# Masked cross-attentions: per-head weight products formed on chip, inverted sums spread by two DMAs

**Profiler page.** How to read it: one execution, slowest core, us unless ns; L and a number is a source line. 1 busy time by engine, 2 the same in 40 slices (tenths; PEclk the granted TensorE clock), 3 DMA queues, 4 the chain that set the end, 5 groups by cost and what they waited for, 6 DMA issues and landing times. The chain is left out here.

```text
span 3449.0 us, 34408 instructions
## 1 busy us (share of the span) xinstructions
PE 2934.5 (85%) x10305; PEld 1458.9 (42%) x10306; DVE 2316.0 (67%) x3735; ACT 1689.9 (49%) x3381; POOL 1176.4 (34%) x992
## 2 busy tenths in 40 slices
PE   7999999998898989999942267888876699999897
PEld 3344444443555654444431132333334444444564
DVE  4688888889166537888567647777776368886143
ACT  2556665565243226666420236666652156665243
POOL 0023333336100004666533004655571036666002
PEclk9999999999899999999976579999987899999998
DMA  2100000000150011010010100000001211100401
GB/s 107 37 0 20 20 20 20 20 11 1 51 141 1 1 70 50 30 39 30 1 63 12 39 10 20 11 10 11 1 1 44 83 40 39 39 30 1 113 1 44
DMA packets 73481, 110.48 MB, mean 32 GB/s; under 512 B 15792, under 2 KB 61776, under 8 KB 71888
## 3 DMA queue, kind: packets, MB, share of 16 engines
q1 hardware_dynamic: 73296, 108.29, 9.7%
HBM read 107.23 MB, written 1.05 MB: 31 GB/s over the span
## 5 line engine op out<-in xcount | busy, mean ns | idle before, releaser
L810 POOL TENSOR_TENSOR acc<-acc,probs 128x512 f32<-128x512 f32 (+2 forms) x768 | 982.8, 1280 | 764.1 <-ACT probs L629 731.3
L529 PE MATMUL psum<-probs,ctx_rows 128*128 128x512 f32 (+1 forms) x1248 | 633.7, 594 | 17.4 <-ACT probs L629 7.7
L512 PE MATMUL psum<-QT,ctxT 128*128 128x512 f32 (+1 forms) x1248 | 634.1, 594 | 4.5 <-ACT ksq L583 2.7
L710 DVE TENSOR_TENSOR probs<-probs,psum 128x512 f32<-128x512 f32 (+2 forms) x832 | 558.3, 675 | 7.2 <-PE psum L553 7.0
L648 ACT COPY probs<-psum 128x512 f32<-128x512 f32 (+2 forms) x624 | 362.9, 582 | 204.6 <-PE psum L512 201.1
L466 PE MATMUL psum<-wk_sb,ctxT 128*128 128x512 f32 (+1 forms) x832 | 389.6, 596 | 10.5 <-ACT ksq L583 9.3
L529 PEld LDWEIGHTS psum<-probs,ctx_rows 128*128 128x128 f32 (+1 forms) x1248 | 233.8, 190 | 320.9 <-issue 283.6
L733 DVE SCALAR_TENSOR_TENSOR top<-psum,hidden,top 128x512 f32<-128x512 f32 (+1 forms) x384 | 287.5, 749 | 121.7 <-ACT probs L648 118.8
L583 ACT ACTIVATE ksq<-psum 128x1024 f32<-128x1024 f32 (+1 forms) x208 | 212.7, 1023 | 284.9 <-PE psum L466 277.3
L629 ACT ACTIVATE probs<-probs,hidden 128x512 f32<-128x512 f32 (+1 forms) x416 | 299.0, 723 | 56.7 <-DVE probs L710 54.7
L807 POOL COPY acc<-probs 128x512 f32<-128x512 f32 x64 | 39.2, 613 | 840.6 <-ACT probs L629 840.6
(11 more groups left out here) (440 smaller groups left out, 3910.7 us busy)
## 6 DMA issues: line engine op xcount, KB each, us to landing
ctx_rows<-in_ctx_rows SPq DMA_DIRECT2D x24, 832.0 KB, 4.5
ctxT<-in_ctx_T SPq DMA_DIRECT2D x24, 800.5 KB, 5.2
ctxT<-in_ctx_T SPq DMA_DIRECT2D x8, 792.5 KB, 4.4
wq_sb<-in_L_xattn_Wq SPq DMA_DIRECT2D x3, 2048.0 KB, 7.5
wo_sb<-in_L_xattn_Wo SPq DMA_DIRECT2D x3, 2048.0 KB, 9.4
wd<-in_L_ffn_wd SPq DMA_DIRECT2D x1, 3072.0 KB, 11.7
w_q<-in_L_attn_w_aq SPq DMA_DIRECT2D x8, 256.0 KB, 3.1
w_o<-in_L_attn_w_ao SPq DMA_DIRECT2D x1, 2048.0 KB, 10.3
```

The source lines that it names most:

```text
L512: nc.tensor.matmul(M.bank[i % BANKS][0:m, :], key, M.QT[:, s, HG * (g % U):HG * (g % U + 1), :], start=True, stop=True).then_inc(S["scored ...
L529: last = nc.tensor.matmul(M.bank[V_BANKS[g % len(V_BANKS)]], rows[0:m, s % 2, t, :], probs[0:m, j % RING, :], start=t == 0, stop=t == NT - 1)
L710: nc.vector.tensor_tensor(x, x, M.bank[M_BANKS[g % len(M_BANKS)]][0:m, :], ALU.subtract).then_inc(S["shifted"], 1)
L810: nc.gpsimd.tensor_tensor(a, a, x, ALU.add).then_inc(S["summed"], 1)
```

**Old kernel.**

- median of 3 runs: 3456.58 us (3451.17 to 3458.02)
- profiled execution: 3450.75 us, span 3449.0 us
- mean granted TensorE clock: 0.928 of full speed
- TensorE busy: 2934.5 us (85% of the span)
- VectorE, ScalarE, GpSimd busy: 67%, 49%, 34%
- DMA, `wq_sb` load, 2048 KB, issue to landing: 7.5 us
- DMA, `ctx_rows` load, 832 KB, issue to landing: 4.5 us
- DMA, `w_q` load, 256 KB, issue to landing: 3.1 us

**Task.**

```python
q = y @ Wq                                   # (8, 64, 16*128)
k, v = ctx @ Wk, ctx @ Wv                    # kv_heads <= 16, shared among heads
p = softmax(where(mask, q_h @ k_h.T / sqrt(128), -inf))
x = x + concat_h(p_h @ v_h) @ Wo             # Wo: (16*128, 256)
# per head: q_h k_h^T = y (Wq_h Wk_h^T) ctx^T ; (p_h ctx) (Wv_h Wo_h)
```

**Patch.** For each head, `Wq_h Wk_h^T` (256 by 128) and `Wv_h Wo_h` (128 by 256) are formed on chip, in PSUM banks 2 to 7, by TensorE inside the layer norm's stage, ahead of its transposes, and copied out by ScalarE between the square root and the copy of the transposes. Their four weight arrays are loaded one sublayer earlier, before `ffn_L0` and before the loads of `ffn_L2`. `head_queries` then has two matmuls and one copy per head, with copies split between ScalarE and VectorE over four banks; the output has four matmuls per token tile and head and no copy, and its additions to `x` follow each token tile. The query tile is laid out by head. The inverted sums of a group go by a DMA of 2 KB to memory and back by a DMA that spreads them over 128 partitions (256 KB), in place of four transposes; the division comes two tile steps later.

```diff
-def head_queries(nc, M, A, Wq, WkT, kv_heads, source): ...
+class FoldedWeights:
+    def __init__(...):
+        for sem, dst, src in ((0, self.wkT, A[layer + "_WkT"]), (0, self.wqT, A[layer + "_WqT"]), (1, self.wvT, A[layer + "_WvT"]),
+                              (1, self.wo, A[layer + "_Wo"].rearrange("(h p) m -> p h m", p=P))):
+            nc.sync.dma_start(dst[:, :, :], src).then_inc(self.arrived[sem], 16)
+    def multiply(self, pe, S):
...
+            if n < len(self.items):
+                for j in range(4):
+                    last = nc.tensor.matmul(self.bank(n)[:, j * P:(j + 1) * P], self.wqT[:, h + j, k * P:(k + 1) * P],
+                                            self.wkT[:, (h + j) * self.kv // HEADS, :], start=True, stop=True)
+            else:
...
+                for j in range(2):
+                    last = nc.tensor.matmul(self.bank(n)[:, j * DIM:(j + 1) * DIM], self.wvT[:, (h + j) * self.kv // HEADS, :],
+                                            self.wo[:, h + j, :], start=True, stop=True)
+def head_queries(nc, M, F, source):
+    layernorm(nc, M, F)
...
+                for k in range(KD):
+                    last = nc.tensor.matmul(M.bank[2 + h % RING], F.qk[:, k, h, :], M.XNT[:, k, :], start=k == 0, stop=k == KD - 1)
@@ layernorm, block.tensor
+                if fold:
+                    fold.multiply(pe, S)
                 for t in range(TILES):
                     pe.wait_ge(S["ln_ready"], t + 1)
@@ context_columns
+            DIVIDE = 6 if kind == "mask" else 4
+                def spread_rest(g):
+                    sp.wait_ge(S["rest_ready"], g + 1)
...
+                    sp.dma_start(beside[g % 2], rest[:, g % 2, :]).then_inc(S["rest_stored"], 16)
+                    sp.wait_ge(S["rest_stored"], 16 * (g + 1))
+                    sp.dma_start(inverse[:, g % 2, :], beside[g % 2].rearrange("p b -> (p b)").unsqueeze(0).broadcast_to([P, N])).then_inc(S["rest_loaded"], 16)
...
-                    if g is not None:
+                    if g is not None and kind != "mask":
                         pe.wait_ge(S["rest_ready"], g + 1)
...
+                            dve.wait_ge(S["rest_loaded"], 16 * (g + 1))
...
+                            nc.vector.tensor_tensor(x, x, inverse[:, g % 2, :].rearrange("p (e q b) -> p b e q", b=4, e=2),
+                                                    ALU.mult).then_inc(S["divided"], 1)
+def folded_heads_out(nc, M, F, by_head):
+            for t in range(TILES):
+                for h in range(HEADS):
+                    last = nc.tensor.matmul(M.bank[t][:, 0:DIM], by_head[:, h, t * P:(t + 1) * P], F.vo[:, h, :], start=h == 0,
+                                            stop=h == HEADS - 1)
@@ attention_and_experts_L0, ffn_L2
         attention_L0(nc, M, A, W.issue)
+        M.folded = FoldedWeights(nc, M, A, "L1_xattn")
         ffn_L0(nc, M, A, W)
...
 def ffn_L2(nc, M, A):
+    M.folded = FoldedWeights(nc, M, A, "L3_xattn")
```

More of the change, by code:

```diff
@@ L102, in refine, with layernorm @@
     step(nc.vector.tensor_tensor(y, y, t, ALU.mult))
-def layernorm(nc, M, residual_in=None):
+def layernorm(nc, M, fold=None):
     with ExitStack() as ctx:
@@ L111, in layernorm @@
         var = ctx.enter_context(nc.sbuf_tensor(unique("ln_var"), [P, 2, TILES], F32))
-        with stage(nc, "ln_step", "ln_var", "ln_root", "ln_ready", "ln_turned") as (block, S):
+        with stage(nc, "ln_step", "ln_var", "ln_root", "ln_ready", "ln_turned", "folded", "fold_kept") as (block, S):
             @block.vector
@@ L142, in _ @@
                 nc.scalar.sqrt(rstd[:, :], var[:, 0, :]).then_inc(S["ln_root"], 1)
+                if fold:
+                    fold.keep(act, S)
                 act.wait_ge(S["ln_turned"], 1)
@@ L145, in _ @@
                     nc.scalar.copy(M.XNT[:, k, :], M.bank[k][:, :])
[L152 to L200, removed]
@@ new lines, with __init__, sb, bank @@
+class FoldedWeights:
+    BANKS = 6
+    def __init__(self, nc, M, A, layer):
+        self.nc, self.M = nc, M
+        self.kv = A[layer + "_Wk"].shape[1] // HD
+        self.stack, self.raw, self.semaphores = ExitStack(), ExitStack(), ExitStack()
+        def sb(name, shape, where):
+            return where.enter_context(nc.sbuf_tensor(unique(name), shape, F32, side="right"))
+        self.qk, self.vo = sb("w_qk", [P, KD, HEADS, CDIM], self.stack), sb("w_vo", [P, HEADS, DIM], self.stack)
+        self.wqT, self.wkT = sb("wqT", [P, HEADS, DIM], self.raw), sb("wkT", [P, self.kv, CDIM], self.raw)
+        self.wvT, self.wo = sb("wvT", [P, self.kv, CDIM], self.raw), sb("wo", [P, HEADS, DIM], self.raw)
+        self.arrived = [self.semaphores.enter_context(nc.semaphore(unique("fold_in"))) for _ in range(2)]
+        for sem, dst, src in ((0, self.wkT, A[layer + "_WkT"]), (0, self.wqT, A[layer + "_WqT"]), (1, self.wvT, A[layer + "_WvT"]),
+                              (1, self.wo, A[layer + "_Wo"].rearrange("(h p) m -> p h m", p=P))):
+            nc.sync.dma_start(dst[:, :, :], src).then_inc(self.arrived[sem], 16)
+        self.items = [(k, h) for k in range(KD) for h in range(0, HEADS, 4)]
+        self.count = len(self.items) + HEADS // 2
+    def bank(self, n):
+        return self.M.bank[2 + n % self.BANKS]
+    def multiply(self, pe, S):
+        nc = self.nc
+        for n in range(self.count):
+            if n >= self.BANKS:
+                pe.wait_ge(S["fold_kept"], n - self.BANKS + 1)
+            if n == 0:
+                pe.wait_ge(self.arrived[0], 32)
+            if n < len(self.items):
+                k, h = self.items[n]
+                for j in range(4):
+                    last = nc.tensor.matmul(self.bank(n)[:, j * P:(j + 1) * P], self.wqT[:, h + j, k * P:(k + 1) * P],
+                                            self.wkT[:, (h + j) * self.kv // HEADS, :], start=True, stop=True)
+            else:
+                h = 2 * (n - len(self.items))
+                if h == 0:
+                    pe.wait_ge(self.arrived[1], 32)
+                for j in range(2):
+                    last = nc.tensor.matmul(self.bank(n)[:, j * DIM:(j + 1) * DIM], self.wvT[:, (h + j) * self.kv // HEADS, :],
+                                            self.wo[:, h + j, :], start=True, stop=True)
+            last.then_inc(S["folded"], 1)
+    def keep(self, act, S):
+        for n in range(self.count):
+            act.wait_ge(S["folded"], n + 1)
+            if n < len(self.items):
+                k, h = self.items[n]
+                dst = self.qk[:, k, h:h + 4, :].rearrange("p h c -> p (h c)")
+            else:
+                h = 2 * (n - len(self.items))
+                dst = self.vo[:, h:h + 2, :].rearrange("p h m -> p (h m)")
+            self.nc.scalar.copy(dst, self.bank(n)).then_inc(S["fold_kept"], 1)
+    def folded(self):
+        for sem in self.arrived:
+            self.nc.sync.sem_clear(sem)
+        release_later(self.semaphores)
+        self.raw.close()
@@ new lines, in head_queries, with kept, _ @@
+def head_queries(nc, M, F, source):
+    RING = 4
+    layernorm(nc, M, F)
+    F.folded()
+    with stage(nc, "projected", "by_act", "by_dve") as (block, S):
+        def kept(engine, h):
+            engine.wait_ge(S["by_act"] if h % 2 else S["by_dve"], h // 2 + 1)
+        @block.sync
+        def _(sp):
+            source.issue()
+        @block.tensor
+        def _(pe):
+            for h in range(HEADS):
+                if h >= RING:
+                    kept(pe, h - RING)
+                for k in range(KD):
+                    last = nc.tensor.matmul(M.bank[2 + h % RING], F.qk[:, k, h, :], M.XNT[:, k, :], start=k == 0, stop=k == KD - 1)
+                last.then_inc(S["projected"], 1)
+        @block.scalar
+        def _(act):
+            for h in range(1, HEADS, 2):
+                act.wait_ge(S["projected"], h + 1)
+                nc.scalar.copy(M.QT[:, :, h, :], M.bank[2 + h % RING].rearrange("p (b q) -> p b q", b=BATCH)).then_inc(S["by_act"], 1)
+        @block.vector
+        def _(dve):
+            for h in range(0, HEADS, 2):
+                dve.wait_ge(S["projected"], h + 1)
+                nc.vector.tensor_copy(M.QT[:, :, h, :], M.bank[2 + h % RING].rearrange("p (b q) -> p b q", b=BATCH)).then_inc(S["by_dve"], 1)
@@ L381, in context_columns @@
             hidden8, hidden = source.hidden8, sb("hidden", [P, BATCH, NT])
+            inverse, beside = sb("inverse", [P, 2, N]), A["inverses"]
         if norm:
@@ L391, in context_columns @@
         SLOTS = 3 if norm else 1
-        with stage(nc, "ready", "scored", "by_act",
+        with stage(nc, "ready", "scored", "rest_stored", "rest_loaded", "by_act",
                    "by_dve", "maxed", "top_turned", "most_ready", "most_spread", "shifted", "exped", "valued", "summed",
@@ L398, in context_columns @@
             flat = M.psum[:, :, :].rearrange("p a b -> p (a b)")
-            STEPS = range(-LEAD, NI + VAL + 6)
+            DIVIDE = 6 if kind == "mask" else 4
```

(79 more changed lines are left out.)

**Outcome.** Change in run time: -1.1%.

The changed kernel takes 3416.86 us (median of 4 runs, 3416.17 to 3419.34) against 3456.04 us before (4 runs, 3451.17 to 3458.02): 39.2 us less, a ratio of 0.989 (95% interval 0.9873 to 0.9907). The forecast was 3421 us, 3404 to 3443.

A forecast was written before the change was run, and what follows sets the result against it. TensorE was taken to bound both masked attentions, so TensorE work removed comes off the end. Terms: 55 + 14 + 6 - 24 - 8 - 7 = 36 us faster, 3421 us, range 3404 to 3443 us.

The forecast's parts named there:

- Columns removed from queries and output: Both attentions: one 512-column matmul of 0.86 us fewer per head in queries and in output, 27.5 us per attention, 55 us saved.
- What comes with them: Queries and output: the wait for query weights, the first wait on a copy and the last additions give perhaps 6 us.
- The fold ahead of the transposes: Layer norm stage: 13.7 us per attention at full clock, part hidden, part at half clock; 12 us each, 24 us lost.
- The inverted sums by DMA: Groups of context_columns: dropping the spreading by TensorE saves 0.44 us in each of 32 groups, 14 us.
- The end of the attention: After the last group, two dependent DMAs of about 2 and 3 us replace 1.1 us of transposes: 4 us each, 8 us lost.
- ffn_L2 behind the folded weights: Before ffn_L2: about 5 MB goes ahead of its own loads for 14 us, layer norm hides about 8: 7 us lost.
- the loads ahead of ffn_L0: Before ffn_L0, ahead of the first attention: nothing else is loaded there, so nothing is lost.
- The strongest way to lose: Groups: inverted sums return after 9 us, VectorE 1.5 us late in 32 groups stops TensorE; with slower ffn_L2 3470 us; slower 0.05.

**Why the prediction was right, and which terms were off.**

The main cause is TensorE time taken out of stretches where TensorE works without a break. A query head needs 4 records of 0.43 us in place of 6, and the output drops a 512-column matmul per head: the two query stages became 32.7 us shorter and the two output stages 29.6 us, 62.3 us together by the traces. The fold takes 13.8 us of that back and the early loads of the folded weights 12.9 us. The spread of the inverted sums by DMA saved 12.3 us among the groups and lost 12.2 us at their end. With the fold alone, and the sums spread by TensorE as before, the kernel took 3417.45 us, the whole gain (3416.86 with both); with the DMA spread alone it took 3452.53 us against 3453.69, no gain. Putting one idle 512-column matmul per head back into the queries, with no copy or wait, cost 26.1 us; the two query stages grew by the 27.5 us that 32 matmuls of 0.86 us make. The output's matmuls were not put back, so that its share is read from the trace.

Point by point, by the traces:

- Columns removed from queries and output, forecast 55 us: the idle matmuls put back in the queries cost 0.82 us each by the total and 0.86 us by the stages, the size of the sum.
- What comes with them (the wait for query weights, first matmuls, last additions), forecast 6 us, measured 12.4: 5.1 us of waits for query weights are gone (idle before the first query matmul 4.12 and 3.77 us before, 1.41 and 1.40 after); the query stages lost 5.2 us and the output stages 2.0 us beyond the columns. Before, the queries started at half clock (0.51 from 1260 to 1265 us, behind 4.1 us of waiting); now the fold stands ahead of them and they start at full clock (1.00 from 1264 to 1293 us). That was not foreseen.
- The fold ahead of the transposes, forecast 24 us because part of it was to run at half clock. It ran at 1.00 in both attentions, behind only 0.76 and 0.78 us of idle TensorE after the previous sublayer. The layer norm stage is 13.8 us longer in both together; with the vanished waits put back, the fold delays the queries by 18.9 us. This term was sized too high.
- The inverted sums by DMA, forecast 14 us saved, measured 12.3 between the first and last score matmul (the transposes of the last two of 16 groups never lay there: 28 times 0.44 us, not 32).
- The end of the attention, forecast 8 us lost, measured 12.2. The two DMAs after the last group cost 4.8 and 4.5 us, near the 4 us each that were forecast. Missed, as the step that this term lacked, was what the new division does to GpSimd in the drain, the tile steps behind the last score matmul. There the running sum on GpSimd sets the pace: twelve additions without a wait, 16.8 us before, and the last sums can be turned only after them. The division now reads both inputs from SBUF, and a GpSimd addition that runs beside it takes 1.9 to 2.2 us in place of 1.27. Two divisions fall beside such additions, one right behind the last score matmul and one in the middle of the twelve, which then took 17.6 and 17.5 us; the turning of the last sums came 1.5 and 1.4 us later by it. In the drain the inverse of the last group but one also came 2.50 us late, so that VectorE, ScalarE and the value matmuls paused, but GpSimd did not wait once in its twelve additions, and this pause cost nothing of its own. This account of the 1.5 us rests on the traces; no run changed the division's inputs alone. So the spread nets nothing; with the last two groups of each attention spread by TensorE the kernel took 3404.84 us.
- ffn_L2 behind the folded weights, forecast 7 us lost, measured 12.9. The step that failed is that the layer norm would hide 8 us of the 14. Before, ffn_L2's own loads already ended that wait: TensorE was idle for 2.43 us ahead of the first product, where the queries of the changed kernel, which wait for no load, have 1.4 us. So there was no room left, and TensorE's wait grew to 14.55 us. With the folded weights requested behind them the kernel took 3404.47 us and the sublayer 42.2 us, as before. The size is uncertain by some 2 us: the four profiled kernels with the early loads have 53.1 to 54.9 us for this sublayer, against 42.0 before. That the loads ahead of ffn_L0 would cost nothing held: the first attention starts at 1247.7 us, against 1249.8 before.
- The strongest way to lose, VectorE late in each of 32 groups, did not come: among the groups TensorE is busy for 332 of 335 us. The division comes 7.1 us after the issue of the store (not the 9 us that were counted on), and the round trip needs 5.4 to 5.8 us of them: 1.4 to 2.6 us from the store of 2 KB to the issue of the load, 3.2 to 4.4 us for the load. It fits, with 1.2 to 1.8 us to spare.

The forecast of 3421 us hit 3416.9 partly by errors that cancel: by the traces, 11.5 us too little on the fold's side (6.4 on what comes with the columns, 5.1 on the fold) against 13.2 us too little cost elsewhere (4.2 at the end, 5.9 in ffn_L2, 1.7 on the spread, 1.4 in the load wait of the sublayer behind the second attention). The rest, 4.9 us between the 34.3 us of the traces and the 39.2 us of the medians, is for the most part that the profiled execution of before was faster than its median. That last load wait varied from 11.7 to 13.9 us among the seven profiles with no clear cause, and stays open. The kernel with both remedies, the last two groups by TensorE and the folded weights requested last, was not run.

**What to carry to other kernels.**

Where TensorE runs without a gap, count its columns: a product of two weights formed once per layer pays when it takes fewer columns than the matmuls that it makes unnecessary in all heads (here 14.1 us of fold against 27.5 us of matmuls per attention). Placed in a stage where TensorE would wait, it can also leave the next stage at full clock, as it did here. Moving a small step to a DMA round trip saves TensorE time only while other work covers the trip; look at the last one or two iterations, where nothing does, and leave the old way there. Ask there too which engine sets the pace, and whether the new step slows that one. An early load is not free when small loads that are needed first stand behind it: request those first.

**What the runs showed of the hardware.**

- A VectorE product with both inputs in SBUF slows the GpSimd addition that runs beside it. Timeline of the changed kernel:

```profile
1656.64 1.08 DVE L853 TENSOR_TENSOR QT<-QT,inverse 128x512 f32<-128x512 f32 x1
...
1656.93 1.93 POOL L887 TENSOR_TENSOR acc<-acc,probs 128x512 f32<-128x512 f32 x1 [0.43 <-ACT probs L697]
```

  The addition takes 1.93 us in place of 1.27. Where the two were read off, the one that began later was the longer: in the second attention an addition was under way from 3140.38, and the division that began beside it at 3140.46 took 2.10 us in place of 1.09. The division itself takes 1.09 us in place of 0.68 (second input from PSUM and contiguous before, from SBUF at a stride of four elements now; the two were not tried apart). Over the kernel the mean addition went from 1280 to 1316 ns, to 1317 with the DMA spread alone and to 1278 with the fold alone, so it comes with the DMA spread and its division. In the Trainium skill, the page "SBUF — State Buffer", section "Who interferes with whom", says that a VectorE instruction with two SBUF inputs contends with a GpSimd instruction that reads SBUF; these traces agree.
- A round trip of 2 KB out and 256 KB back costs 5.6 us after the last group (1685.35 to 1690.93) against 1.2 us for four transposes at half clock (from the end of the reciprocal, 1701.91, to the division, 1703.12, in the kernel before).
- With 5 MB queued, SyncE was held for 8.59 us by the request of an 8 KB load, so the loads behind it were not even issued in that time; requested ahead of the 5 MB, the same load held it for 0.39 us.
- The clock of a stage depended on what stood ahead of it: the queries had 0.51 from 1260 to 1265 us in the kernel before, where TensorE had been idle for 4.5 us, had turned eight tiles in 2.0 us and been idle for 4.1 us again. The queries of the changed kernel had 1.00 right behind 14.1 us of fold, 1.0 us of transposes and a pause of 1.4 us.
